# A message-passing layer on 50,000 nodes: the sum of two products moves from GpSimd to VectorE

## The chip, the cores and the metric

The kernel runs on one core of one Trainium2 chip. A core has TensorE (PE), VectorE (DVE), ScalarE (ACT), GpSimd (POOL) and SyncE (SP), each with its own instruction queue; they order their work among each other by semaphores. The metric is the device time of one launch in microseconds. 

## The reference

Each of 50,000 nodes has 160 values: 64 scalars and 32 vectors of three components. They are normalised (mean and variance over the 160 values) and clipped at zero, which gives `h`. Each of 50,000 edges has a source node, a destination node and 32 values (8 scalars, 8 vectors). An edge takes the row `h[dst]`, forms a tensor product with its edge values, multiplies by `Wm`, and the message is summed at the node `src`:

```
xs, xv = _split(x, MUL0_N, MUL1_N)
es, ev = _split(e, MUL0_E, MUL1_E)
s1 = jnp.einsum('ea,eb,abc->ec', xs, es, W1) * (1.0 / np.sqrt(MUL0_N * MUL0_E))
s2 = jnp.einsum('eai,ebi,abc->ec', xv, ev, W2) * (1.0 / (np.sqrt(3.0) * np.sqrt(MUL1_N * MUL1_E)))
out_s = (s1 + s2) * inv_sqrt2
v1 = jnp.einsum('ea,ebi,abc->eci', xs, ev, W3) * (1.0 / np.sqrt(MUL0_N * MUL1_E))
v2 = jnp.einsum('eai,eb,abc->eci', xv, es, W4) * (1.0 / np.sqrt(MUL1_N * MUL0_E))
out_v = (v1 + v2) * inv_sqrt2
...
messages = tp @ Wm + bm
agg = jax.ops.segment_sum(messages, row, num_segments=N_NODES)
upd = jnp.concatenate([node_features, agg], axis=-1) @ Wu + bu
return node_features + upd
```

The layer adds its input `x` to that. In `s2` the product of the vectors is summed over the three components `i`. That sum over `i` is where the change is made: the products of the first and the second component can be added before they are multiplied by `W2`, since both meet the same weights.

## The kernel before

There are two passes. The node pass (about the first 380 us) takes nodes in tiles of 512, computes `h`, stores it in `h_dram`, and stores `x` plus the node's own part of the update in the output. It also transposes the edge values into `et_dram`. The change does not touch it.

The edge pass takes the edges in `NB` = 98 blocks of 512 (4 x 128). `k` is the block and `q` = `k` mod 2 its half of the double buffers `hg`, `et`, `operand`, `prod`, `same`, `dd_s` and `row_slot`. For one block:

- GpSimd gathers 4 x 128 rows of `h_dram` by destination into `hg` (`gather`, line 459), two blocks ahead.
- TensorE transposes them (`rows_to_columns`, line 920). ScalarE copies the result to `ht_raw` and on to `operand`; SyncE copies further parts of `ht_raw` to `operand` by 12 DMAs of 64 KB (line 394).
- TensorE replicates the edge values over partitions (`replicate`, line 940) into PSUM, in four steps: `ES` (edge scalars) and `EV0`, `EV1`, `EV2` (first, second and third vector component).
- VectorE multiplies `operand` by these, one step after another, into `prod` (`products`): `ES` as one product of 5120 columns (line 784), each `EV` step as two of 1024 (line 789: node vectors by edge vectors; line 791: node scalars by edge vectors). Between `ES` and `EV0` it compares the edges' owners (`owners`, line 804), and between `EV0` and `EV1` it writes the row numbers of the block before (`row_numbers`, line 820).
- The products of line 789 for the first and for the second component are added, in place, onto the first (`add_products`, line 488). Before the change GpSimd does this.
- TensorE contracts the products with the weights (`contract`, line 953 above all), one block later than VectorE makes them. Its last eight matmuls read the sum and wait for `s_vsum`. Then it makes messages from them (`messages`, lines 997 to 1009), and ScalarE copies these to `dd_s` (line 619).
- GpSimd scatters the 4 x 128 messages onto the output rows with an adding DMA (`scatter`, line 469).

The order of each engine's work is the order in which the code is written; nothing reorders it. GpSimd's queue in block `k` holds, in this order: the two additions of block `k-1`; waits for the transposes of block `k`, for `dst_slot` and for the row numbers; and then four times a gather for block `k+2` and a scatter of block `k-2`. Since scatters add to rows that earlier ones may have touched, the first and the third scatter of a block wait until all scatters issued before them have landed:

```
if t in (0, 2):
    wait(s_mdc, k * 4 + 3 + t // 2)
    if after(k, 1) or t > 0:
        wait(s_scat, k * (G * 16) + t * 16)
```

TensorE's block `k` is: transposes of `k+1`, contraction of `k-1`, replication `EV0` and `EV1` of `k`, messages of `k-1`, replication `EV2` of `k`, the rest of the messages, replication `ES` of `k+1`. SyncE waits at the head of each block for all products of two blocks earlier (line 384) and then loads `et` (96 KB) and `src_rep` (256 KB).

Of the kernel before, what the change touches and what calls it, by code (L numbers as in the profile page):

```python
# [7 lines left out]
ALU = mybir.AluOpType  # L8
# [15 lines left out]
NB = T // G  # L24
# [21 lines left out]
STEPS = 4  # L46
ES, EV0, EV1, EV2 = range(STEPS)
# [3 lines left out]
FIRST = [sum(CHUNKS[v] for v in range(u)) for u in range(STEPS)]  # L51
# [33 lines left out]
def after(k, n):  # L85

    return not isinstance(k, int) or k >= n
# [18 lines left out]
def tp_message_passing(nc, x, src, dst, src_rows, e, w1, w2, w3, w4, wm, bm, wu, bu, out):  # L106
    ctx = ExitStack()
    with ctx:
        def sb(name, shape, dt):
            return ctx.enter_context(nc.sbuf_tensor(name, shape, dt))  # L110

        def sem(name):
            return ctx.enter_context(nc.semaphore(name))
# [43 lines left out]
        prod = sb("prod", [P, 2, PRODUCTS, W], F32)  # L157
# [91 lines left out]
        s_prod = sem("products_ready")  # L249
        s_vsum = sem("vector_products_added")  # L250
# [159 lines left out]
        def _(pool):  # L410
# [22 lines left out]
            def wait(s, value):  # L433


                pool.wait_ge(s, value)
                pool.sem_inc(s_passed, 1)
# [42 lines left out]
            for q in range(RING2):  # L480
                pool.wait_ge(s_bst[q], 16 * (NB // RING))

            def add_products(k, q, h):

                if h == 0:
                    wait(s_prod, k * STEPS + EV1 + 1)
                to = prod[:, q, FIRST[EV0] + h, :]
                pool.tensor_tensor(to, to, prod[:, q, FIRST[EV1] + h, :], ALU.add).then_inc(s_vsum, 1)  # L488

            def edge_block(k, q, with_gather=True):  # L490

                if after(k, 1) and (with_gather or k <= NB):
                    for h in range(2):
                        add_products(k - 1, 1 - q, h)
                if with_gather:
                    wait(s_aux, k * AUX + V_ROWS + 1)
                    wait(s_dslot, k + 3)
                if after(k, 2):
                    wait(s_rows, k - 1)
                for t in range(G):  # L500
                    if with_gather:
                        gather(k + 2, q, t)
                    if after(k, 2):
                        scatter(k - 2, q, t)

            for k in range(4):
                edge_block(k, k % 2)
            with pool.Fori(2, NB // 2 - 1) as i:
                for q in range(2):
                    edge_block(i * 2 + q, q)  # L510
# [163 lines left out]
        def _(dve):  # L674
            v = nc.vector
# [92 lines left out]
            def products(k, q, c, u):  # L768
# [22 lines left out]
                    last = v.tensor_tensor(prod[:, q, f + 2:f + 4, :], op[:, Y3:Y3 + 2, :], banks, ALU.mult)  # L791
                last.then_inc(s_prod, 1)

            def owners(k, q, c):


                dve.wait_ge(s_srl[q], (c + 1) * 16)
                dve.wait_ge(s_mslot, k + 1)
                if after(k, 2):
                    dve.wait_ge(s_md, (k - 2) * 4 + 4)  # L800
                for t in range(G):
                    odd = t % 2
                    hits = same[:, q, t // 2, odd:2 * odd + 1, :].rearrange("p a b -> p (a b)")
                    last = v.scalar_tensor_tensor(out=hits, in0=src_rep[:, q, P * (t - odd):P * (t + 1)],
                                                  scalar=srcf_slot[:, q, 0, t:t + 1],
                                                  in1=upto[:, 1 - odd:2, :].rearrange("p a b -> p (a b)"),
                                                  op0=ALU.is_equal, op1=ALU.mult, accum_out=count[:, t:t + 1])
                last.then_inc(s_count, 1)
                dve.wait_ge(s_count, k + 1)
                v.scalar_tensor_tensor(out=shift[:, :], in0=count[:, :], scalar=1.5, in1=srcf_slot[:, q, 1, :],  # L810
                                       op0=ALU.is_gt, op1=ALU.mult).then_inc(s_shift, 1)
                dve.wait_ge(s_shift, k + 1)
                v.tensor_tensor(row_f[:, q, :], shift[:, :], srcf_slot[:, q, 0, :], ALU.add).then_inc(s_same, 1)
# [8 lines left out]
            def edge_block(k, q, c):  # L822
                products(k, q, c, ES)
                owners(k, q, c)
                products(k, q, c, EV0)
                if after(k, 1):
                    row_numbers(k - 1, 1 - q)
                products(k, q, c, EV1)
                products(k, q, c, EV2)

            def split_bias():

# [22 lines left out]
        def _(pe):  # L855
# [93 lines left out]
            def contract(k, q, final=False):  # L949

                def to_s(half, w, x, start=False, stop=False):
                    for c in range(2):
                        r = mm(tp_s[half][c], w[:, V0 * c:V0 * (c + 1)], x, start=start, stop=stop)  # L953
                    return r

                pe.wait_ge(s_prod, k * STEPS + ES + 1)
                if final:
                    pe.wait_ge(s_tp, k * 2)
                else:
                    pe.wait_ge(s_auxc, (k + 1) * COPIES + Y3_B)  # L960
                e = prod[:, q, FIRST[ES]:FIRST[ES] + 10, :].rearrange("p (j n) w -> p j n w", j=2)
                y = [prod[:, q, FIRST[EV[i3]] + 2:FIRST[EV[i3]] + 4, :] for i3 in range(3)]
                d = [prod[:, q, FIRST[EV[i3]]:FIRST[EV[i3]] + 2, :] for i3 in range(3)]

                to_s(0, w1c[:, 0, 0, :], e[:, 0, 0, :], start=True)
                for i3 in range(2):
                    mm(tp_v[i3], w4c[:, 0, :], e[:, 0, 2 + i3, :], start=True, stop=False)
                to_s(0, w1c[:, 0, 1, :], e[:, 0, 1, :])
                for i3 in range(2):
                    mm(tp_v[i3], w4c[:, 1, :], e[:, 1, 2 + i3, :], start=False, stop=False)  # L970
                for j in range(2):
                    mm(tp_v2[j], w4c[:, j, :], e[:, j, 4, :], start=True, stop=False)
                to_s(1, w1c[:, 1, 0, :], e[:, 1, 0, :], start=True)
                to_s(0, w1c[:, 1, 1, :], e[:, 1, 1, :])
                pe.wait_ge(s_prod, k * STEPS + EV2 + 1)
                for i3 in range(2):
                    mm(tp_v[i3], sum_b[:, :], y[i3][:, 0, :], start=False, stop=False)
                for j in range(2):
                    mm(tp_v2[j], sum_b[:, :], y[2][:, j, :], start=False, stop=True)
                to_s(1, w2c[:, 0, :], d[2][:, 0, :])  # L980
                to_s(0, w2c[:, 1, :], d[2][:, 1, :])
                for i3 in range(2):
                    mm(tp_v[i3], sum_b[:, :], y[i3][:, 1, :], start=False, stop=True)
                pe.wait_ge(s_vsum, (k + 1) * 2)
                to_s(0, w2c[:, 0, :], d[0][:, 0, :], stop=True)
                to_s(1, w2c[:, 1, :], d[0][:, 1, :], stop=True).then_inc(s_contr, 1)

# [98 lines left out]
```

## Time and profile before

| what | value |
|---|---|
| time, median of 3 runs | 2072.17 us (2070.93 to 2072.47) |
| the profiled execution's own time | 2071.15 us |
| its span | 2069.4 us |
| mean granted TensorE clock | 0.958 of full |
| edge pass | from about 385 us to the end |

The span is from the first to the last instruction that the profiler recorded; the time also holds what lies around it, here 1.75 us. The rows that follow further down name instructions by line, engine, operation and `out<-in` with the kernel's own buffer names. "[idle before <-releaser]" is the time for which the engine had nothing to execute ahead of an instruction, and what ended it; "issue" means that nothing the profile shows was waited for. A DMA that GpSimd issues appears as `DMA_INDIRECT` on POOL for as long as GpSimd takes to issue it; its landing comes later and shows only in the chain of waits or as a releaser.

### The profile page before, as it was taken

Reading aid. Unit: us, or ns where it says so; the run is one execution under the profiler, and the core shown is the slowest. Engines: PE = TensorE matmul, PEld = TensorE weight load, DVE = VectorE, ACT = ScalarE, POOL = GpSimd, SP = SyncE. Lnnn points to the kernel's source line nnn. Section 1 sums busy time; section 2 is a strip of 40 time slices with the busy share of each in tenths; the row PEclk is TensorE's granted clock in tenths of the full one; section 3 lists DMA queues with packets and bytes.
Section 4 is the critical chain, followed back from the end, with each engine's and each line's share of the span. In section 5 each row is a group of like instructions: output and inputs, shape, how many; then the busy total and the mean of one; then the engine's idle time right before and its main releaser. Section 6 shows DMA issues by size and latency. Waiting matters only on the chain.

```text
span 2069.4 us, 44724 instructions
## 1 busy us (share of the span) xinstructions
PE 1825.2 (88%) x13148; PEld 1081.0 (52%) x13148; DVE 1717.0 (83%) x3276; ACT 1275.2 (62%) x2554; POOL 1454.1 (70%) x1490
## 2 busy tenths in 40 slices
PE   6999999698988988889988989889888899898985
PEld 5888888444444444444444444444444444444443
DVE  7899999398887888888888887888888888888794
ACT  5777777566566666666666566666665566566662
POOL 4455555357777777777777777777777777777775
PEclk9999999799999999999999999999999999999998
DMA  5999999545554555555555555555555555555452
GB/s 174 343 342 314 315 312 301 160 99 107 105 113 100 117 106 108 109 104 111 105 105 107 105 112 102 112 110 108 106 109 109 105 105 107 108 110 105 101 116 34
DMA packets 198776, 290.84 MB, mean 141 GB/s; under 512 B 40834, under 2 KB 123309, under 8 KB 198747
## 3 DMA queue, kind: packets, MB, share of 16 engines
q1 hardware_dynamic: 123256, 226.13, 35.4%
q0 software_dynamic: 75264, 64.28, 22.5%
q8 instruction: 12, 0.20, 0.0%
q14 instruction: 18, 0.14, 0.0%
q10 hardware_dynamic: 226, 0.10, 0.0%
HBM read 107.10 MB, written 106.17 MB: 103 GB/s over the span
## 4 chain that ended last, share of the span: by engine, by line
PE 33%; DMA 18%; issue 17%; POOL 15%; ACT 10%; DVE 3%; SPq 1%; POOLq 1%; ACTq 0%; DVEq 0%
DMA out_rows<-dd_s,row_slot 12%; PE ps L953 11%; POOL out_rows L469 6%; DMA hg<-h_dram,dst_slot 5%; POOL prod L488 5%; POOL hg L459 5%; PE ps L865 3%; PE ps L920 3%; ACT prod L535 3%; PE ps L940 2%; ACT htb L544 2%; PE ps L1004 2%; PE ps L1003 2%; PE ps L867 2%; ACT et_w L548 2%
## 5 line engine op out<-in xcount | busy, mean ns | idle before, releaser
L469 POOL DMA_INDIRECT out_rows<-dd_s,row_slot x392 | 626.5, 1598 | 277.3 <-DMA out_rows<-dd_s,row_slot 164.2
L789 DVE TENSOR_TENSOR prod<-operand,ps 128x1024 f32<-128x1024 f32 x294 | 357.9, 1217 | 246.2 <-PE ps L940 235.7
L784 DVE TENSOR_TENSOR prod<-operand,ps 128x5120 f32<-128x5120 f32 x98 | 537.6, 5485 | 22.9 <-DMA operand<-ht_raw 22.9
L459 POOL DMA_INDIRECT hg<-h_dram,dst_slot x392 | 389.9, 995 | 125.5 <-issue 112.4
L953 PE MATMUL ps<-prod,w1c 128*32 128x512 f32 x1568 | 400.1, 657 | 0.0
L791 DVE TENSOR_TENSOR prod<-operand,ps 128x1024 f32<-128x1024 f32 x294 | 357.3, 1215 | 0.0
L488 POOL TENSOR_TENSOR prod<-prod 128x512 f32<-128x512 f32 x196 | 300.1, 1828 | 21.4 <-DVE prod L791 21.4
L920 PE MATMUL ps<-ident,hg 128*128 128x128 f32 x784 | 122.3, 306 | 177.9 <-DMA hg<-h_dram,dst_slot 177.8
L953 PE MATMUL ps<-prod,w2c 128*32 128x512 f32 x1568 | 268.9, 592 | 0.0
L603 ACT ACTIVATE operand<-ht_raw 32x512 f32<-32x512 f32 x392 | 245.7, 627 | 5.9
L592 ACT ACTIVATE operand<-ps 32x512 f32<-32x512 f32 x392 | 231.8, 591 | 5.9
L940 PE MATMUL ps<-et,rep 96*128 96x512 bf16 x784 | 221.7, 385 | 12.1 <-DVE prod L784 9.2
L586 ACT ACTIVATE ht_raw<-ps 128x512 f32<-128x512 f32 x98 | 58.6, 598 | 280.5 <-PE ps L920 265.4
L920 PEld LDWEIGHTS ps<-ident,hg 128*128 128x128 f32 x784 | 97.2, 155 | 223.3 <-issue 197.6
L619 ACT ACTIVATE m_s<-ps 128x320 f32<-128x320 f32 x196 | 85.8, 438 | 183.3 <-PE ps L1004 167.0
L883 PE MATMUL ps<-wta,hta 128*128 128x160 f32 x784 | 177.1, 308 | 0.0
L953 PEld LDWEIGHTS ps<-prod,w1c 128*32 128x32 f32 x1568 | 89.8, 119 | 159.8 <-issue 159.8
L884 PE MATMUL ps<-wtb,htb 128*128 128x160 f32 x784 | 171.4, 300 | 0.0
L1004 PE MATMUL ps<-wfb,tp 128*128 128x160 f32 x784 | 170.5, 299 | 0.0
L1003 PE MATMUL ps<-wfa,tp 128*128 128x160 f32 x784 | 170.5, 299 | 0.0
L940 PEld LDWEIGHTS ps<-et,rep 96*128 96x128 bf16 x784 | 60.7, 98 | 198.0 <-issue 155.6
L627 ACT ACTIVATE tp<-ps 128x512 f32<-128x512 f32 x196 | 106.4, 594 | 74.7 <-PE ps L953 67.0
(129 smaller groups left out, 3845.7 us busy)
## 6 DMA issues: line engine op xcount, KB each, us to landing
operand<-ht_raw SPq DMA_DIRECT2D x1176, 64.0 KB
h_dram<-prod SPq DMA_DIRECT2D x49, 640.0 KB, 5.3
out_rows<-prod SPq DMA_DIRECT2D x49, 640.0 KB, 3.6
src_rep<-srcf_dram SPq DMA_DIRECT2D x98, 256.0 KB
prod<-in_x SPq DMA_DIRECT2D x27, 640.0 KB, 7.1
prod<-in_x SPq DMA_DIRECT2D x22, 560.0 KB, 5.1
et_dram<-et_w SPq DMA_DIRECT2D x49, 192.0 KB, 5.4
et<-et_dram SPq DMA_DIRECT2D x98, 96.0 KB, 2.0
```

Source lines behind the costliest of these rows:

```text
L459: pool.indirect_dma_start(out=hg[:, q, t, :], out_offset=None, in_=h_dram, in_offset=bass.IndirectOffsetOnAxis(ap=dst_slot[:, q, t:t + 1], ...
L469: pool.indirect_dma_start(out=out, out_offset=bass.IndirectOffsetOnAxis(ap=row_slot[:, q, t:t + 1], axis=0), in_=dd_s[:, q, t, :], in_offs ...
L488: pool.tensor_tensor(to, to, prod[:, q, FIRST[EV1] + h, :], ALU.add).then_inc(s_vsum, 1)
L592: last = nc.scalar.activation(operand[V0 * r:V0 * (r + 1), q, XV + 2, :], ps[P - V0:P, 7, :], ACT.Copy)
L603: last = nc.scalar.activation(operand[V0 * r:V0 * (r + 1), q, XV + 1, :], ht_raw[S0 + V0:P, :], ACT.Copy)
L784: last = v.tensor_tensor(prod[:, q, f:f + 10, :].rearrange("p (j n) w -> p j n w", j=2), op[:, None, XS:XS + 5, :].to_broadcast(shape), ba ...
L789: v.tensor_tensor(prod[:, q, f:f + 2, :], op[:, XV + i3:XV + i3 + 1, :].to_broadcast([P, 2, W]), banks, ALU.mult)
L791: last = v.tensor_tensor(prod[:, q, f + 2:f + 4, :], op[:, Y3:Y3 + 2, :], banks, ALU.mult)
L920: r = nc.tensor.transpose(ps[:, bank, P * t:P * (t + 1)], hg[:, q, t, at:at + P], ident[:, :])
L940: last = mm(banks[:, j, :], rep[:, r, :], et[:, q, :], start=True, stop=True)
L953: r = mm(tp_s[half][c], w[:, V0 * c:V0 * (c + 1)], x, start=start, stop=stop)
L1003: mm(o, tp[:, 0, P * t:P * (t + 1)], wfa[:, :], start=False, stop=False)
```

## The change

GpSimd's two additions of 512 columns per block are taken out, and VectorE does one of 1024 columns at the end of its block, after the products of `EV2`. `s_vsum` now counts one per block, and TensorE's wait in `contract` is changed accordingly. GpSimd in the edge pass keeps only gathers and scatters; with its additions goes its wait for the products of the block before.

```diff
--- before.py
+++ after.py
@@ -480,18 +480,8 @@
             for q in range(RING2):
                 pool.wait_ge(s_bst[q], 16 * (NB // RING))
 
-            def add_products(k, q, h):
-
-                if h == 0:
-                    wait(s_prod, k * STEPS + EV1 + 1)
-                to = prod[:, q, FIRST[EV0] + h, :]
-                pool.tensor_tensor(to, to, prod[:, q, FIRST[EV1] + h, :], ALU.add).then_inc(s_vsum, 1)
-
             def edge_block(k, q, with_gather=True):
 
-                if after(k, 1) and (with_gather or k <= NB):
-                    for h in range(2):
-                        add_products(k - 1, 1 - q, h)
                 if with_gather:
                     wait(s_aux, k * AUX + V_ROWS + 1)
                     wait(s_dslot, k + 3)
@@ -791,6 +781,12 @@
                     last = v.tensor_tensor(prod[:, q, f + 2:f + 4, :], op[:, Y3:Y3 + 2, :], banks, ALU.mult)
                 last.then_inc(s_prod, 1)
 
+            def add_products(k, q):
+
+                dve.wait_ge(s_prod, k * STEPS + EV1 + 1)
+                to = prod[:, q, FIRST[EV0]:FIRST[EV0] + 2, :]
+                v.tensor_tensor(to, to, prod[:, q, FIRST[EV1]:FIRST[EV1] + 2, :], ALU.add).then_inc(s_vsum, 1)
+
             def owners(k, q, c):
 
 
@@ -827,6 +823,7 @@
                     row_numbers(k - 1, 1 - q)
                 products(k, q, c, EV1)
                 products(k, q, c, EV2)
+                add_products(k, q)
 
             def split_bias():
 
@@ -981,7 +978,7 @@
                 to_s(0, w2c[:, 1, :], d[2][:, 1, :])
                 for i3 in range(2):
                     mm(tp_v[i3], sum_b[:, :], y[i3][:, 1, :], start=False, stop=True)
-                pe.wait_ge(s_vsum, (k + 1) * 2)
+                pe.wait_ge(s_vsum, k + 1)
                 to_s(0, w2c[:, 0, :], d[0][:, 0, :], stop=True)
                 to_s(1, w2c[:, 1, :], d[0][:, 1, :], stop=True).then_inc(s_contr, 1)
```

On GpSimd, before, from the last gather and scatter of one block to the first two of the next (`hg` gathered rows, `dd_s` messages, `out_rows` the output, `prod` the products):

```order
L459 DMA hg<-h_dram,dst_slot 128x160
L469 DMA out_rows<-dd_s,row_slot 50256x160
L488 TENSOR_TENSOR prod<-prod 128x512 x2
L459 DMA hg<-h_dram,dst_slot 128x160
L469 DMA out_rows<-dd_s,row_slot 50256x160
L459 DMA hg<-h_dram,dst_slot 128x160
L469 DMA out_rows<-dd_s,row_slot 50256x160
```

After, at the same place:

```order
L459 DMA hg<-h_dram,dst_slot 128x160
L469 DMA out_rows<-dd_s,row_slot 50256x160
L459 DMA hg<-h_dram,dst_slot 128x160
L469 DMA out_rows<-dd_s,row_slot 50256x160
L459 DMA hg<-h_dram,dst_slot 128x160
L469 DMA out_rows<-dd_s,row_slot 50256x160
L459 DMA hg<-h_dram,dst_slot 128x160
```

The additions between the fourth scatter of a block and the first gather of the next are gone; the transfers keep their order.

On VectorE, before, from the products of `EV1` to the large product of the next block:

```order
L789 TENSOR_TENSOR prod<-operand,ps 128x1024
L791 TENSOR_TENSOR prod<-operand,ps 128x1024
L769 REGISTER_ALU
L789 TENSOR_TENSOR prod<-operand,ps 128x1024
L791 TENSOR_TENSOR prod<-operand,ps 128x1024
L769 ISA
L773 ISA
L774 REGISTER_ALU
L784 TENSOR_TENSOR prod<-operand,ps 128x5120
```

After (lines 779, 781 and 774 are the former 789, 791 and 784, and 788 is the addition; `REGISTER_ALU` and `ISA` rows belong to waits):

```order
L779 TENSOR_TENSOR prod<-operand,ps 128x1024
L781 TENSOR_TENSOR prod<-operand,ps 128x1024
L759 REGISTER_ALU
L779 TENSOR_TENSOR prod<-operand,ps 128x1024
L781 TENSOR_TENSOR prod<-operand,ps 128x1024
L788 TENSOR_TENSOR prod<-prod 128x1024
L759 ISA
L763 ISA
L764 REGISTER_ALU
L774 TENSOR_TENSOR prod<-operand,ps 128x5120
```

An addition of 1024 columns stands between the last product of a block and the next block's large product; everything that follows on VectorE's queue stands behind it.

## Rows read from the trace of the kernel before

**Rows 1.** The page, part 1: busy time of each engine, share of the span, instructions.
```profile
PE 1825.2 (88%) x13148; PEld 1081.0 (52%) x13148; DVE 1717.0 (83%) x3276; ACT 1275.2 (62%) x2554; POOL 1454.1 (70%) x1490
```

**Rows 2.** The page, part 4: shares of the chain of waits by line.
```profile
DMA out_rows<-dd_s,row_slot 12%; PE ps L953 11%; POOL out_rows L469 6%; DMA hg<-h_dram,dst_slot 5%; POOL prod L488 5%; POOL hg L459 5%; PE ps L865 3%; PE ps L920 3%; ACT prod L535 3%; PE ps L940 2%; ACT htb L544 2%; PE ps L1004 2%; PE ps L1003 2%; PE ps L867 2%; ACT et_w L548 2%
```

**Rows 3.** Groups by line, GpSimd, 438.7 to 2015: xcount, busy us, mean ns, idle before.
```profile
L469 POOL DMA_INDIRECT out_rows<-dd_s,row_slot x376 | 601.6, 1600 | 260.0 <-DMA out_rows<-dd_s,row_slot 149.7 <-issue 106.7 <-ACT dst_slot L568 2.1
L459 POOL DMA_INDIRECT hg<-h_dram,dst_slot x375 | 373.5, 996 | 100.8 <-issue 93.1 <-DMA out_rows<-dd_s,row_slot 3.5 <-DVE prod L791 2.1
L488 POOL TENSOR_TENSOR prod<-prod 128x512 f32<-128x512 f32 x188 | 289.5, 1846 | 0.7 <-DVE prod L791 0.7
```

**Rows 4.** Timeline, GpSimd, first and last blocks: start us, duration us, instruction, [idle before].
```profile
438.72 1.64 POOL L469 DMA_INDIRECT out_rows<-dd_s,row_slot  x1 [0.30 <-issue]
...
2010.10 1.59 POOL L469 DMA_INDIRECT out_rows<-dd_s,row_slot  x1 [0.30 <-issue]
...
2015.05 1.57 POOL L469 DMA_INDIRECT out_rows<-dd_s,row_slot  x1 [0.79 <-DMA out_rows<-dd_s,row_slot]
...
2023.45 1.56 POOL L469 DMA_INDIRECT out_rows<-dd_s,row_slot  x1 [0.30 <-issue]
...
2027.73 1.56 POOL L469 DMA_INDIRECT out_rows<-dd_s,row_slot  x1 [0.17 <-issue]
...
2038.42 2.52 POOL L488 TENSOR_TENSOR prod<-prod 128x512 f32<-128x512 f32 x2 [1.20 <-DVE prod L791]
```

**Rows 5.** Timeline, GpSimd, one block.
```profile
1205.03 1.59 POOL L469 DMA_INDIRECT out_rows<-dd_s,row_slot  x1 [0.30 <-issue]
1206.09 3.09 POOL L488 TENSOR_TENSOR prod<-prod 128x512 f32<-128x512 f32 x2
1209.34 0.99 POOL L459 DMA_INDIRECT hg<-h_dram,dst_slot  x1 [0.16 <-DMA out_rows<-dd_s,row_slot]
1210.63 1.59 POOL L469 DMA_INDIRECT out_rows<-dd_s,row_slot  x1 [0.30 <-issue]
...
1213.83 1.59 POOL L469 DMA_INDIRECT out_rows<-dd_s,row_slot  x1 [0.30 <-issue]
...
1218.41 1.59 POOL L469 DMA_INDIRECT out_rows<-dd_s,row_slot  x1 [1.69 <-DMA out_rows<-dd_s,row_slot]
```

**Rows 6.** Waits of the whole run: us in total, times, longest us.
```profile
PE ps L920 <- DMA hg<-h_dram,dst_slot: 177.8, 86, 8.6
```

**Rows 7.** Chain of waits, two stretches: start us, us, piece.
```profile
936.83 5.30 DMA out_rows<-dd_s,row_slot
...
1205.03 4.23 DMA out_rows<-dd_s,row_slot
```

**Rows 8.** Timeline, ScalarE, messages of block 0 copied.
```profile
433.94 0.44 ACT L619 ACTIVATE dd_s<-ps 128x320 f32<-128x320 f32 x1
```

**Rows 9.** Timeline, VectorE, two large products and one vector product.
```profile
422.76 5.49 DVE L784 TENSOR_TENSOR prod<-operand,ps 128x5120 f32<-128x5120 f32 x1
...
436.78 5.48 DVE L784 TENSOR_TENSOR prod<-operand,ps 128x5120 f32<-128x5120 f32 x1
...
1264.42 1.22 DVE L789 TENSOR_TENSOR prod<-operand,ps 128x1024 f32<-128x1024 f32 x1 [2.53 <-PE ps L940]
1265.56 1.22 DVE L791 TENSOR_TENSOR prod<-operand,ps 128x1024 f32<-128x1024 f32 x1
```

**Rows 10.** Line 804, the owner comparison: ns min/median/max; then its wide form, busy, mean.
```profile
L804 DVE SCALAR_TENSOR_TENSOR same<-src_rep,srcf_slot,upto x392: 339/434/544, 411.7 to 2032.6; 128x128 f32<-128x128 f32 x196
...
L804 DVE SCALAR_TENSOR_TENSOR same<-src_rep,srcf_slot,upto 128x256 f32<-128x256 f32 x196 | 94.7, 483 | 0.0
```

**Rows 11.** Timeline, TensorE, head of three blocks, [idle before].
```profile
1206.72 1.09 PE L920 MATMUL ps<-ident,hg 128*128 128x128 f32 x8 [2.71 <-DMA hg<-h_dram,dst_slot]
...
1223.05 1.09 PE L920 MATMUL ps<-ident,hg 128*128 128x128 f32 x8 [0.22 <-DMA hg<-h_dram,dst_slot]
...
1239.89 0.33 PE L920 MATMUL ps<-ident,hg 128*128 128x128 f32 x1 [2.52 <-DMA hg<-h_dram,dst_slot]
```

## The prediction

> **What bounds the kernel now.** I read the busy shares first. TensorE is busy 88% of the span, VectorE 83%, GpSimd 70% [rows 1], so a reader would suspect TensorE. The chain of waits says otherwise: its costliest line is the landing of scatters, 12%, ahead of TensorE's costliest, 11%, and GpSimd's scatters, additions and gathers follow with 6%, 5% and 5% [rows 2]. So I went to the queue that issues them. In the stretch from the first scatter to the last gather, 1576 us long, GpSimd spent 601.6 us on the scatters, 373.5 us on the gathers and 289.5 us on the additions, and before the scatters it stood idle 149.7 us for earlier scatters to land; another 199.8 us of "issue" (106.7 and 93.1) are the 0.3 us steps between its transfers [rows 3]. These make 1614 us of 1576 (the additions' records overlap the transfer ahead of them by about 0.5 us): GpSimd is never free. It is a loop on its own, and it sets the pace.
>
> The period of that loop: the first scatter of edge block 0 starts at 438.72, that of block 94 at 2015.05 [rows 4], so 1576.33 / 94 = 16.77 us per block. One block of it, from the timeline [rows 5]: first scatter 1210.63, second 1213.83 (3.20 later), third 1218.41 (4.58 later: it had to wait for the first two to land); the fourth follows the third as the second does the first. Then come the additions. From the fourth scatter of the block before, 1205.03, to the next first scatter, 1210.63, it is 5.60 us: 1.06 to the additions' start, 3.09 of them, 0.16, a gather of 1.00 and 0.3. Sum 16.58; some blocks take longer, hence 16.77.
>
> The others follow it. TensorE waits at the head of a block for gathered rows, 177.8 us in 86 waits over the run [rows 6], and VectorE waits for what TensorE replicates after that.
>
> **The change, part by part.**
> 1. GpSimd loses 196 additions, one pair per block. Taking the pair away would let the first scatter start 0.3 + 1.00 + 0.3 + 1.59 = 3.2 us after the fourth, as inside a pair. But a wait becomes next: the first scatter also waits until all scatters of the block before have landed. So the 5.60 us become landing of the fourth scatter plus about 0.8 us. Bounds: the pair second to third, where only that wait counts, took 4.58. The same pair fourth to first has one clean case, at the end of the gathers, where no gather follows and the additions were over in time: 2010.10 to 2015.05, 4.95 us, the last 0.79 of it marked as waiting for the landing [rows 4]. In the chain of waits the fourth scatter's landing is at 4.23 us, which with 0.8 gives 5.0; a late one took 5.30, which would give 6.1 [rows 7]. I take 4.95, the row of the very same place. Saved: 5.60 - 4.95 = 0.65 us per block, times 94 = 61 us. Ends: 4.58, as second to third, gives 1.02 x 94 = 96 us; a landing half way between 4.23 and 5.30 gives 5.57 and so nearly nothing, 3 us.
> 2. GpSimd's first block starts earlier. Now its chain starts after the additions of block 1, which waited for VectorE; the first scatter is at 438.72 [rows 4]. Without them it waits for the first messages to be copied, which ended at 433.94 + 0.44 = 434.38 [rows 8], and that copy itself moves about 1.1 us later, because VectorE has one addition more ahead of it. So about 435.7: 3 us earlier. Ends 0 and 4.
> 3. At the end the last pair of additions waited 1.20 us for VectorE's products, and the scatters behind it waited with it [rows 4]. Saved: about 1 us.
> 4. VectorE gains 98 additions of 1024 columns. None with both inputs in SBUF and this width is in the trace. Below: the products of the same width take 1.22 us and follow each other closer (1264.42 to 1265.56; 1.14 here) [rows 9]. Above: the owner comparison, which reads SBUF twice, takes 483 ns for 256 columns [rows 10]; a column more costs (5.49 - 1.22) us / 4096 = 1.04 ns, by the large product and the small one [rows 9], so 483 + 768 x 1.04 = 1.28 us. I take 1.14 of advance. Its own wait is for products that were finished two instructions earlier, so it costs nothing. Queued behind it is the next block's large product, and all of VectorE's block moves with that.
>    Where VectorE is held by nobody a block takes 436.78 - 422.76 = 14.02 us [rows 9]. With the addition 15.16, or 15.3 at the upper bound. That is below the new GpSimd period of 16.77 - 0.65 = 16.12. The cover is VectorE's idle time before its first vector product, 2.53 us in the block shown [rows 9]. It shrinks to about 0.7 (2.53 less 0.65 less 1.14); were it gone, each further 0.1 us on VectorE would cost 9.8 us in the run.
> 5. TensorE's last wait in the contraction now counts one addition instead of two. The addition ends on VectorE just before the next large product, several us before TensorE gets to it. No cost and no gain.
>
> TensorE too must fit into 16.12. From 1223.05 to 1239.89 is 16.84, less a wait of 2.52 = 14.3 us of own work. After a longer wait it is more: from 1206.72 to 1223.05 is 16.33, less 0.22 = 16.1 [rows 11]. So even its slow blocks just fit, and its average of the two, 15.2, does.
>
> Sum: 61 + 3 + 1 = 65 us. The profiled execution took 2071.15 us (span 2069.4 and 1.75 around it), which gives 2006; the median shown is 1.0 us above it, so I forecast 2007.
>
> One rule speaks against item 4. The owner comparison stays between 339 and 544 ns in all its 392 runs [rows 10], though it reads SBUF twice and GpSimd issues transfers most of the time. The Trainium skill (SBUF — State Buffer, Who interferes with whom) says that a VectorE instruction with two SBUF inputs and a GpSimd instruction that reads SBUF take the same read interface, and that the second to start is blocked until the first is done. By the rule an addition that starts behind a scatter's issue could be held for the rest of it. The trace has no sign of that for a transfer's issue, so the sum leaves it out; it is the third rival below.
>
> **The rivals.**
> - The landing decides less than I think. If the fourth scatter lands like the second, the pair takes 4.58 and the saving is 96 + 4 = 100 us: 1972. If it even lands as in the tail (2023.45 to 2027.73, 4.28) [rows 4], GpSimd's loop is 1.32 us shorter, 15.45, and VectorE's 15.2 to 15.3 is next: 2072 - 124 - 4 = 1944. For it: the second scatter's landing has as much traffic beside it. Against it: the only clean case of this place, 4.95.
> - The landing gets later and takes the place of the additions. The fourth scatter goes out just as SyncE starts the next block's loads, of 96 and 256 KB. VectorE's end of block, which releases these, moves against the scatter when the period changes. Were it late (5.30, so 6.1 to the next) in half of the blocks and 4.95 in the others, the mean is 5.53: 0.07 x 94 + 4 = 11 us, 2061. For it: that late landing exists. Against it: it is rare on the chain.
> - Slower: VectorE becomes the bound. If each addition is held behind a scatter's issue of 1.59 us [rows 5], it takes up to 1.28 + 1.59 = 2.87 us; VectorE's block is 14.02 + 2.87 = 16.89, 0.12 more than today's 16.77, and 98 x 0.12 = 12 us: 2084. It decides from 2.75 us per addition (16.77 - 14.02); below it the run gets no slower. Against it: the 544 ns maximum above, and that issues cover only part of the time.
> - The change does not do what it says: nothing else keeps the additions on GpSimd, so I give this nothing.
>
> **How the numbers follow.** Forecast case, 4.95 give or take 0.25 us, 1983 to 2031: 0.60. Landing as the second scatter's or shorter: 0.17. Late landing, little gained: 0.14, of which 0.04 within 0.2% (4 us) of before and 0.02 beyond it on the slow side. VectorE bound and slower: 0.04. Slower or equal for a reason I don't see: 0.05, of which 0.02 equal. Below the line of 0.2%, about what a measurement of this kernel can tell, are 0.02 + 0.04 + 0.03 = 0.09, equal 0.06, faster 0.85. The range should leave out two in ten: 1974 cuts the shortest landings, 2046 the late ones. Steps 2 and 3 move it by at most 4 us.
>
> **What would show it.** Right: no additions on GpSimd; its first scatter starts 4.9 to 5.0 us after the fourth and is marked as waiting for the landing; the wait per block for landings about doubles, from 149.7 us in 94 blocks; the additions on VectorE take 1.2 us; VectorE's idle time before its first vector product falls to under 1 us; TensorE still waits for gathered rows, less than 177.8 us. Wrong: VectorE without idle time in a block, which would make it the bound; a fourth scatter landing at 3.8 us (more gain) or above 4.7 (less); additions longer than 1.3 us; TensorE blocks of over 16.1 us without a wait for gathered rows.

## The result, and the profile after

The changed kernel takes 1960.22 us, median of 4 runs (1950.26 to 1967.33), beside 2071.73 us of the kernel before: a ratio of 0.9458 (95% interval 0.9406 to 0.9511). In a later session it took 1950.22 (1946.58 to 1955.13), ratio 0.9414 (0.9388 to 0.9440). The prediction said 2007, with a range of 1974 to 2046, so the change is right in sign and too small in size: 65 us were forecast and 111 to 121 came. The profiled execution took 1953.65 us (span 1951.8), with a mean granted clock of 0.984 beside 0.958 before. No run separates what that clock gave TensorE; the normal block, as shown below, is not paced by TensorE.

The page of the changed kernel, part 1 (busy us, share of the span, instructions) and part 4 (shares of the chain of waits, by engine and by line), to be read beside [rows 1, 2]; lines 774, 779 and 781 are the former 784, 789 and 791:

```profile
PE 1788.4 (92%) x13148; PEld 1063.3 (54%) x13148; DVE 1823.4 (93%) x3374; ACT 1275.8 (65%) x2554; POOL 1222.6 (63%) x1294
...
PE 22%; DVE 20%; DMA 19%; issue 17%; ACT 10%; POOL 9%; SPq 1%; POOLq 1%; DVEq 1%; ACTq 0%
DMA out_rows<-dd_s,row_slot 15%; DVE prod L774 9%; PE ps L950 5%; POOL out_rows L469 5%; POOL hg L459 4%; DVE prod L781 4%; PE ps L862 3%; ACT prod L525 3%; DMA hg<-h_dram,dst_slot 3%; ACT htb L534 3%; PE ps L937 2%; ACT et_w L538 2%; PE ps L864 2%; DVE same L800 2%; DVE prod L779 2%
```

VectorE has gone from 83% to 93%, and its large product is now the second line of the chain, where before it was not among the fifteen shown. How tightly it runs is seen in its timeline, from the addition (788) of one block to that of the next (start us, duration us, instruction):

```profile
650.62 1.22 DVE L788 TENSOR_TENSOR prod<-prod 128x1024 f32<-128x1024 f32 x1
651.76 5.48 DVE L774 TENSOR_TENSOR prod<-operand,ps 128x5120 f32<-128x5120 f32 x1
659.02 1.22 DVE L779 TENSOR_TENSOR prod<-operand,ps 128x1024 f32<-128x1024 f32 x1
...
665.88 1.22 DVE L788 TENSOR_TENSOR prod<-prod 128x1024 f32<-128x1024 f32 x1
667.02 5.48 DVE L774 TENSOR_TENSOR prod<-operand,ps 128x5120 f32<-128x5120 f32 x1
```

There is no bracket, that is no idle time, ahead of the product at 659.02, where the kernel before waited 2.53 us [rows 9]. The large products are 15.26 us apart. That is 14.02 us of old work [rows 9], 1.14 for the addition (650.62 to 651.76) and 0.1 that the rows leave open. By the starts of all 98 large products, 86 of the 97 steps are within 0.1 us of 15.26; the mean is 15.51, since a few steps are up to 5.6 us longer. In the kernel before the mean was 16.70. The difference, 1.19 x 97 = 115 us, is all of the gain but 2 us:

```profile
L774 DVE TENSOR_TENSOR prod<-operand,ps x98: 5473/5480/5489, 405.6 to 1910.3; 128x5120 f32<-128x5120 f32 x98
```

(First and last start; before, 406.3 and 2026.3.) The waits of the whole run (us in total, times, longest) have changed to:

```profile
POOL out_rows L469 <- DMA out_rows<-dd_s,row_slot: 274.6, 170, 3.3
...
PE ps L917 <- DMA hg<-h_dram,dst_slot: 78.5, 69, 8.6
...
DVE prod L779 <- PE ps L937: 22.3, 10, 5.6
```

TensorE's waits for gathered rows are less than half of [rows 6]. GpSimd now waits for landings twice in a block. One block of its timeline, SyncE's load of `src_rep` beside it:

```profile
625.43 1.59 POOL L469 DMA_INDIRECT out_rows<-dd_s,row_slot  x1 [0.30 <-issue]
...
630.05 1.59 POOL L469 DMA_INDIRECT out_rows<-dd_s,row_slot  x1 [1.74 <-DMA out_rows<-dd_s,row_slot]
...
633.25 1.59 POOL L469 DMA_INDIRECT out_rows<-dd_s,row_slot  x1 [0.31 <-issue]
...
636.13 0.34 SPq L386 DMA_DIRECT2D src_rep<-srcf_dram  x1
...
637.52 1.59 POOL L469 DMA_INDIRECT out_rows<-dd_s,row_slot  x1 [1.40 <-DMA out_rows<-dd_s,row_slot]
```

From the fourth scatter (633.25) to the next first one (637.52) it is 4.27 us. The prediction had put 4.95 here. Inside a pair the step is 3.19 to 3.20 us, and from the second scatter to the third (625.43 to 630.05) it is 4.62. So GpSimd's block is 3.19 + 4.62 + 3.20 + 4.27 = 15.28 us, level with VectorE's 15.26. Which of the two holds the pace, and why the landing became shorter, is what the experiments are for.

### The profile page after: what moved, and what is told of

The parts are those of the page before. It is cut to its first block, busy times and chain, and to the rows that moved or that the text cites. A ratio compares the mean times of both kernels' runs of the same rounds, so it can differ in the third digit from the quotient of the medians.

```text
span 1951.8 us, 44434 instructions
## 1 busy us (share of the span) xinstructions
PE 1788.4 (92%) x13148; PEld 1063.3 (54%) x13148; DVE 1823.4 (93%) x3374; ACT 1275.8 (65%) x2554; POOL 1222.6 (63%) x1294
## 4 chain that ended last, share of the span: by engine, by line
PE 22%; DVE 20%; DMA 19%; issue 17%; ACT 10%; POOL 9%; SPq 1%; POOLq 1%; DVEq 1%; ACTq 0%
DMA out_rows<-dd_s,row_slot 15%; DVE prod L774 9%; PE ps L950 5%; POOL out_rows L469 5%; POOL hg L459 4%; DVE prod L781 4%; PE ps L862 3%; ACT prod L525 3%; DMA hg<-h_dram,dst_slot 3%; ACT htb L534 3%; PE ps L937 2%; ACT et_w L538 2%; PE ps L864 2%; DVE same L800 2%; DVE prod L779 2%
## 5 line engine op out<-in xcount | busy, mean ns | idle before, releaser
L459 POOL DMA_INDIRECT hg<-h_dram,dst_slot x392 | 406.6, 1037 | 166.3 <-issue 122.1
L950 PE MATMUL ps<-prod,w1c 128*32 128x512 f32 x1568 | 361.9, 604 | 0.0
L937 PE MATMUL ps<-et,rep 96*128 96x512 bf16 x784 | 227.6, 385 | 32.1 <-DVE prod L774 23.4
L917 PE MATMUL ps<-ident,hg 128*128 128x128 f32 x784 | 111.9, 288 | 79.0 <-DMA hg<-h_dram,dst_slot 78.5
L937 PEld LDWEIGHTS ps<-et,rep 96*128 96x128 bf16 x784 | 53.2, 97 | 237.0 <-issue 93.0
L950 PEld LDWEIGHTS ps<-prod,w1c 128*32 128x32 f32 x1568 | 83.7, 111 | 139.0 <-issue 138.8
L917 PEld LDWEIGHTS ps<-ident,hg 128*128 128x128 f32 x784 | 90.0, 146 | 122.8 <-issue 72.1
L600 ACT ACTIVATE operand<-ps 128x512 f32<-128x512 f32 x196 | 106.4, 595 | 63.0 <-PE ps L928 63.0
L800 DVE SCALAR_TENSOR_TENSOR same<-src_rep,srcf_slot,upto 128x128 f32<-128x128 f32 (+1 forms) x392 | 140.6, 414 | 0.0
```

The lines of the kernel that those rows point to most:

```text
L459: pool.indirect_dma_start(out=hg[:, q, t, :], out_offset=None, in_=h_dram, in_offset=bass.IndirectOffsetOnAxis(ap=dst_slot[:, q, t:t + 1], ...
L917: r = nc.tensor.transpose(ps[:, bank, P * t:P * (t + 1)], hg[:, q, t, at:at + P], ident[:, :])
L937: last = mm(banks[:, j, :], rep[:, r, :], et[:, q, :], start=True, stop=True)
```

## The experiments

Three theories of the pace. **V**: VectorE alone sets it; GpSimd has room. **P**: GpSimd's chain of scatters sets it and VectorE follows. **VP**: VectorE's 15.26 and GpSimd's 15.28 happen to meet, and GpSimd's lack of reserve makes the few long blocks. And one of the landing: **L**: the fourth scatter lands late when SyncE's 256 KB load of `src_rep` is under way; VectorE's addition has moved the two apart.

**1. The reference again** (a_ref: the changed kernel, unchanged).

> The changed kernel again, as the reference for the other runs on this chip. 1950 to 1967 us, as in its four runs so far; VectorE's large products start 15.26 us apart in nearly nine blocks of ten, whatever the total time is. If the spread of 17 us comes from blocks that are longer, VectorE's idle time before its vector products differs between a short and a long run, and the 15.26 does not.

1950.22 us. In the profiled execution 83 of the last 95 steps are within 0.1 us of 15.26, as in the first one. Where the spread between runs comes from stays open, as the long runs (1967 us) have no trace.

**2. No addition at all** (no_add).

```diff
                 products(k, q, c, EV2)
-                add_products(k, q)
...
-                pe.wait_ge(s_vsum, k + 1)
```

> The changed kernel with VectorE's addition left out too (the second component's part is missing from the output; TensorE doesn't wait for it). VectorE's own work is then about 14.1 us per block. Theory V (VectorE alone sets the new pace, GpSimd has room): the pace falls to TensorE's 14.3 us, 97 x 1.2 = 116 us less, about 1845. Theory VP (GpSimd's chain of scatters is at nearly the same 15.25 us: 2 x 3.19 + 4.59 + 4.30): only the longer blocks go, 97 x 0.25 = 24 us less, about 1930, and TensorE waits for gathered rows again.

2000.05 us (1995.31 to 2006.83), ratio 0.9647 (0.9622 to 0.9672). Both expectations failed, and so did the sign: taking 98 additions off the busiest engine made the kernel 50 us *slower* than with them. The step of the large products is 16.03 us on average, and VectorE has idle time again, 167.8 us in 80 waits. The waits, and one block with its landing from the chain of waits (the last line):

```profile
POOL out_rows L469 <- DMA out_rows<-dd_s,row_slot: 353.5, 180, 3.7
DVE prod L779 <- PE ps L936: 167.8, 80, 7.3
PE ps L916 <- DMA hg<-h_dram,dst_slot: 142.4, 82, 8.6
...
1223.55 1.59 POOL L469 DMA_INDIRECT out_rows<-dd_s,row_slot  x1 [0.30 <-issue]
1223.65 0.34 SPq L386 DMA_DIRECT2D src_rep<-srcf_dram  x1
...
1228.72 1.76 POOL L469 DMA_INDIRECT out_rows<-dd_s,row_slot  x1 [2.29 <-DMA out_rows<-dd_s,row_slot]
...
1223.55 4.33 DMA out_rows<-dd_s,row_slot
```

In this block the load goes out 0.10 us after the fourth scatter (over all blocks about 1 us in the median), the scatter lands after 4.33 us, and the next one starts 5.17 us after it. Over all blocks the median of that step is 5.03. In the changed kernel the load went out 2.88 us after the scatter (633.25, 636.13), which landed 0.56 us later:

```profile
633.25 3.44 DMA out_rows<-dd_s,row_slot
```

The block of no_add is nearly the block that the prediction described (4.95 and 16.12 us), and it came without VectorE's addition.

The records of all fourth scatters show the same. Where the load starts 0 to 1.2 us after the scatter, the landing takes 4.54 us on average here (42 blocks) and 4.34 in the kernel before (50 blocks); where it starts 2 to 4 us after it, 3.42 and 3.46.

**3. The load moved** (no_add_late, after_late). SyncE issues the load behind its twelve operand copies instead of ahead of them.

```diff
                     load_et(k, q)
                     replicate_operands(k, q)
+                    load_rep(k, q)
```

(`load_rep` is the load of `src_rep`, taken out of `load_et`.)

> no_add (no addition on any engine, the second component's part is missing from the output) with SyncE's 256 KB load of src_rep issued behind its twelve operand copies instead of ahead of them. no_add ran at 2000 us, slower than with the addition, and its fourth scatter landed after 4.14 us on average instead of 3.56. Theory L (the landing is long when that load is under way at the same time, and VectorE's addition had moved the load away from it): the fourth scatter lands in about 3.45 us, fourth to first takes 4.3 us, GpSimd's block 15.3, so about 2000 - 97 x 0.7 = 1930 us. Rival: the landing depends on something else that VectorE's pace changes (TensorE, the gathers): still 4.1 us and about 2000. If the load now meets the second scatter, second to third grows from 4.63 and takes part of the gain back.

1953.59 us: 46 of the 50 us of experiment 2 are gained back, from the place of one DMA in SyncE's queue. The row of the load, then the fourth scatter and the first of the next block:

```profile
1218.44 0.44 SPq L388 DMA_DIRECT2D src_rep<-srcf_dram  x1
...
1222.61 1.59 POOL L474 DMA_INDIRECT out_rows<-dd_s,row_slot  x1 [0.30 <-ACT dst_slot L563]
...
1227.13 1.59 POOL L474 DMA_INDIRECT out_rows<-dd_s,row_slot  x1 [1.63 <-DMA out_rows<-dd_s,row_slot]
```

4.52 us here, 4.38 in the median. The second scatter did not pay: second to third stays at 4.62. Theory L holds in direction; 1930 was too low, as 4.38 is still above 4.3 and long blocks stay. This run also measures GpSimd's chain by itself: VectorE has no addition here and waits 127.7 us for TensorE, and yet the step of the large products is 15.52 us on average, as long as the changed kernel's 15.51. Taking the addition away gains nothing even with the load out of the way, which speaks against theory V.

> The changed kernel with that load moved in the same way. VectorE stays at 15.26 us per block. Theory L: the fourth scatter's landings of 4 to 5.2 us disappear and with them the longer blocks, 97 x 0.2 = 20 us less than 1950, about 1930. Rival (the longer blocks come from transfers that are held behind VectorE's addition): 1950 as before. Does the second scatter pay instead, it can be slower than 1950.

1953.25 us, ratio 0.9419 beside 0.9414: no gain. The late landings are gone (the longest of the fourth scatter, 5.2 us in a_ref, is now 4.3), and the long blocks are not. They have another source.

**4. The same in the kernel before** (before_late).

> The kernel before, with the 256 KB load of src_rep behind the twelve operand copies. Theory L: the fourth scatter's landing, 4.06 us on average, falls to about 3.5, but GpSimd's additions and the gather cover it, fourth to first stays 5.6 us and the time stays at 2072 give or take 5. Rival: the landing stays at 4.06, and then the load is not its cause.

2073.56 us, ratio 0.9998 (0.9988 to 1.0007). The fourth scatter's landing, worked out from all its records, falls from about 4.05 us on average to about 3.5, and the step from fourth to first stays at 5.60: additions and gather cover it. So the load lengthens the landing in the kernel before as well, and costs nothing there.

**5. A second addition on VectorE** (add_twice).

```diff
                 v.tensor_tensor(to, to, prod[:, q, FIRST[EV1]:FIRST[EV1] + 2, :], ALU.add).then_inc(s_vsum, 1)
+                over = prod[:, q, FIRST[EV1]:FIRST[EV1] + 2, :]
+                v.tensor_tensor(over, over, prod[:, q, FIRST[EV1] + 2:FIRST[EV1] + 4, :], ALU.add).then_inc(s_twice, 1)
```

> VectorE does a second addition of the same size behind the first, onto products that nobody reads later. Theory V or VP: VectorE's block becomes 15.26 + 1.13 = 16.39 us, GpSimd then has room for every landing and no block is longer: 97 x (16.39 - 15.50) = 86 us more, about 2040. Theory P (GpSimd's chain sets the pace and VectorE only follows): less than 50 us more.

2044.31 us (2043.39 to 2045.09), 94 us more than a_ref, with 86 expected. The step is 16.41, and 94 of 95 are within 0.1 of it. VectorE is a bound of the changed kernel: the normal block is longer by the whole second addition (16.41 - 15.26 = 1.15 us). Times 97 that is 112 us; 94 came, since the long blocks are gone. GpSimd has 1.15 us more per block here, so this is what VP says.

**6. Additions on GpSimd as well** (pool_too): VectorE's stays, and GpSimd again adds a pair of 512 columns at the head of its block.

```diff
+            def add_pair(k, q, h):
+                if h == 0:
+                    wait(s_vsum, k + 1)
+                over = prod[:, q, FIRST[EV1] + h, :]
+                pool.tensor_tensor(over, over, prod[:, q, FIRST[EV2] + h, :], ALU.add).then_inc(s_pair, 1)
```

> VectorE's addition stays, and GpSimd again does a pair of additions of the old size at the old place, onto products that nobody reads later. If GpSimd's queue alone set the pace of the kernel before, this runs at 16.8 us per block, as before: 2072 give or take 15 us. If the gain of the change came from anything on TensorE or VectorE (an earlier sum, say), it stays well below 2050.

2129.63 us, ratio 1.0284 (1.0261 to 1.0307): the gain is gone, which points to GpSimd's queue; but it is 59 us above the kernel before in the same session (2070.98), which neither expectation held. The edit adds waits of its own (VectorE's on `s_pair` is not shown above, nor is the call at the head of the block): GpSimd's pair waits for VectorE's addition, at the end of VectorE's block, and stood idle for it 77.7 us in 48 waits, more than the 59. A clean repetition of the old pace it is not.

```profile
POOL prod L489 <- DVE prod L800: 77.7, 48, 13.8
```

**7. Scatters in pairs** (pairs: on the changed kernel; pairs_before: on the kernel before). Each pair of scatters is issued back to back, and its two gathers behind it, into the time in which GpSimd would wait for the pair to land.

```diff
-                for t in range(G):
-                    if with_gather:
-                        gather(k + 2, q, t)
-                    if after(k, 2):
-                        scatter(k - 2, q, t)
+                for p in range(2):
+                    if after(k, 2):
+                        for t in (2 * p, 2 * p + 1):
+                            scatter(k - 2, q, t)
+                    if with_gather:
+                        for t in (2 * p, 2 * p + 1):
+                            gather(k + 2, q, t)
```

> The changed kernel, with each pair of scatters issued back to back and the two gathers behind it, into the time in which GpSimd waits for the pair to land. GpSimd's block is then 2 x (1.89 + 4.5) = 12.8 us instead of 15.3. Theory VP (VectorE sets the pace at 15.26 and GpSimd's chain at the same height makes the longer blocks): every block 15.26, 97 x (15.47 - 15.26) = 20 us less than 1950, about 1930. Theory P (GpSimd's chain is the bound): far below, towards 1850.

1931.72 us (1931.32 to 1933.83), ratio 0.9316 (0.9300 to 0.9331). The last 95 steps of the large product are all within 0.1 us of 15.26, and GpSimd waits for landings only 119.2 us instead of 267.8 (first a_ref, then pairs):

```profile
POOL out_rows L469 <- DMA out_rows<-dd_s,row_slot: 267.8, 167, 3.3
...
POOL out_rows L469 <- DMA out_rows<-dd_s,row_slot: 119.2, 93, 3.5
```

That is theory VP. With room on GpSimd the pace is VectorE's 15.26 in every block, which rules out P; and the long blocks go, which V would not give. Both queues were at their limit in the changed kernel, and its long blocks came with a GpSimd chain without reserve.

The new order also moves the load next to the second scatter: in 81 blocks it starts 0 to 1.2 us after it, and that scatter then lands after 5.13 us on average. In pairs_before the load starts 1 to 4 us ahead of it, and the same landing takes 3.53. SyncE's row and the landing from the chain of waits, in pairs:

```profile
1215.96 0.34 SPq L386 DMA_DIRECT2D src_rep<-srcf_dram  x1
...
1215.76 5.59 DMA out_rows<-dd_s,row_slot
```

Here the long landing costs nothing, since VectorE sets the pace.

> The kernel before, additions on GpSimd, with each pair of scatters back to back and its two gathers behind. GpSimd's block is 1.89 + 4.5 + 1.89 + (1.59 + 2 x 1.29 + 2.7) = 15.2 us, VectorE's 14.1, TensorE's 14.3. If only GpSimd's queue matters, about 16.77 - 15.2 = 1.5 us per block less than before, 1925 to 1945: as much as the change itself gives, without touching VectorE.

1937.62 us, ratio 0.9344 (0.9329 to 0.9360), inside the expected 1925 to 1945: a little faster than the change itself (0.9414), with the additions still on GpSimd and VectorE untouched. Its block on GpSimd, first scatter, additions, next first scatter:

```profile
1204.20 1.63 POOL L469 DMA_INDIRECT out_rows<-dd_s,row_slot  x1 [0.17 <-issue]
...
1216.77 2.51 POOL L488 TENSOR_TENSOR prod<-prod 128x512 f32<-128x512 f32 x2
1219.44 1.63 POOL L469 DMA_INDIRECT out_rows<-dd_s,row_slot  x1 [0.17 <-issue]
```

15.24 us, as worked out (15.2).

**8. In pairs, and the addition halved** (pairs_split): 512 columns on VectorE, 512 on GpSimd, each with its own semaphore.

```diff
-                to = prod[:, q, FIRST[EV0]:FIRST[EV0] + 2, :]
-                v.tensor_tensor(to, to, prod[:, q, FIRST[EV1]:FIRST[EV1] + 2, :], ALU.add).then_inc(s_vsum, 1)
+                to = prod[:, q, FIRST[EV0], :]
+                v.tensor_tensor(to, to, prod[:, q, FIRST[EV1], :], ALU.add).then_inc(s_vsum, 1)
...
+                to = prod[:, q, FIRST[EV0] + 1, :]
+                pool.tensor_tensor(to, to, prod[:, q, FIRST[EV1] + 1, :], ALU.add).then_inc(s_vsum2, 1)
```

> As pairs, and half of the addition (512 columns) goes back to GpSimd, half stays on VectorE. VectorE's block is 14.12 + 0.60 = 14.7 us, GpSimd's 12.8 + 1.6 = 14.4, TensorE's 14.3. Theory VP: 97 x 0.75 = 73 us less than 1950, about 1877, faster than every other kernel so far. If additions of VectorE and GpSimd's instructions hold each other up by 0.5 us and more per block, it stays above 1920.

1898.03 us (1894.74 to 1900.03), ratio 0.9153 (0.9138 to 0.9168): the fastest of all, 52 us below a_ref and 34 below pairs, though 21 us above the expected 1877. The page, part 1:

```profile
PE 1768.9 (93%) x13148; PEld 1063.0 (56%) x13148; DVE 1772.2 (94%) x3374; ACT 1275.1 (67%) x2554; POOL 1346.2 (71%) x1392
```

The step is 14.90 us on average, 0.2 above the 14.7 expected, which is 19 of the 21 us; VectorE still shows waits for TensorE, 14.0 us in 35. What makes up the rest stays open.

**9. What holds a transfer's issue** (sbuf_add, psum_add). In the changed kernel some gathers and scatters take far longer to issue than before; all 26 gathers over 1.3 us and scatters over 1.85 us start during VectorE's addition. From its timeline, VectorE's addition and a gather that starts inside it:

```profile
757.44 1.22 DVE L788 TENSOR_TENSOR prod<-prod 128x1024 f32<-128x1024 f32 x1
757.56 1.97 POOL L459 DMA_INDIRECT hg<-h_dram,dst_slot  x1 [0.30 <-issue]
```

1.97 us instead of 0.99. psum_add puts in the place of the addition an instruction as long whose second input is in PSUM; so that TensorE doesn't write these banks too early, `EV2`'s products are announced after it, in both kernels.

```diff
-                v.tensor_tensor(to, to, prod[:, q, FIRST[EV1]:FIRST[EV1] + 2, :], ALU.add).then_inc(s_prod, 1)
+                v.tensor_tensor(to, prod[:, q, FIRST[EV1]:FIRST[EV1] + 2, :], pair_of(EV2), ALU.mult).then_inc(s_prod, 1)
```

> The changed kernel, but the products of the third component are announced only after VectorE's addition (one semaphore fewer, everything behind them 1.13 us later). It is the reference for psum_add: both inputs of the addition in SBUF. As in the changed kernel some gathers that start during the addition take up to 2.0 us instead of 0.99 and some scatters up to 2.5 instead of 1.59. About 1950, or somewhat more for the later announcement.

> The same with a multiplication of an SBUF by a PSUM input in place of the addition (the second component's part of the output is wrong), as long and at the same place. Theory H (a transfer's issue on GpSimd is held behind a VectorE instruction that reads SBUF twice): no gather longer than 1.25 us and no scatter longer than 1.85 us starts during it, and the longer blocks get fewer, 5 to 20 us less than sbuf_add. Rival (any VectorE instruction, or the semaphores at this place, slow the issue): the long gathers and scatters stay.

sbuf_add took 1945.01 us, ratio 0.9374 (0.9358 to 0.9390), and psum_add 1940.60, ratio 0.9357 (0.9342 to 0.9373). The later announcement was expected to cost nothing or a little; sbuf_add is instead slightly faster than a_ref (0.9374 beside 0.9414), and why was not tested. The gathers' durations (ns, minimum/median/maximum), first of sbuf_add:

```profile
L459 POOL DMA_INDIRECT hg<-h_dram,dst_slot x392: 940/993/1979, 389.0 to 1882.7; - x196
```

and of psum_add:

```profile
L459 POOL DMA_INDIRECT hg<-h_dram,dst_slot x392: 940/992/1232, 387.1 to 1878.5; - x196
```

Theory H holds for the durations: with a PSUM input no gather is longer than 1.23 us and no scatter longer than 1.84. Of the gathers that start during the instruction itself, 61 in psum_add, none takes more than 1.01 us. For the time the theory hardly holds: 4 us less where 5 to 20 were expected, with intervals that overlap. That the time lost at the issue was mostly time that GpSimd would have waited for a landing anyway is likely, but not shown.

## Why the prediction missed

**What bounds the kernel before: right.** GpSimd's queue was the bound. Reordering that queue alone (pairs_before) gave 6.6%, with the additions where they were. Giving the pair back to it (experiment 6) removed the gain too, but with waits of its own, so it is the weaker sign.

**Step 1, the term that failed.** The prediction put 4.95 us between the fourth scatter and the next first one, and 0.65 us of gain per block. Measured: 4.27 in the block shown, against 5.60 before, so 1.33 us that GpSimd could have saved per block. The block on average got 1.19 us shorter (16.70 to 15.51), since the normal block then met VectorE's 15.26 and a few were longer. 0.54 us more than forecast, times 97, is 52 us; the forecast was 47 us too high beside 1960 and 57 beside 1950.

The reason lies in the row that was chosen as the clean one. SyncE's rows beside it, from the trace of the kernel before:

```profile
2009.90 0.34 SPq L385 DMA_DIRECT2D et<-et_dram  x1
2010.43 0.34 SPq L386 DMA_DIRECT2D src_rep<-srcf_dram  x1
```

The scatter at 2010.10 [rows 4] had SyncE's 256 KB load 0.33 us behind it, and took 4.95 to the next. The one at 2023.45 [rows 4] had no load beside it, as the loads were over, and took 4.28. The prediction took 4.28 for a landing, but the scatter at 2027.73 has no wait for one (0.17, "issue"): the additions ahead of it set the 4.28, and the landing was over by then. So that row bounds the landing from above. Both rows stood in the prediction; the second was read as the tail and not as the case without the load. It also had no operand copies beside it; that the load is what counts is shown by experiments 3 and 4. What had to be asked of 4.95 was: when will the load go out, once the pace has changed? It waits for the end of VectorE's products of a block (SyncE's wait at line 384 of the kernel before), and the load of `et` ahead of it starts 0.66 us after that end, before and after the change alike. With the addition in each of VectorE's blocks these ends fall later against GpSimd's scatters, and the load comes 2.9 us behind the fourth scatter in the median in place of 0.4.

**Step 4, VectorE's addition.** The size was right: 1.14 us of advance, 1.21 to 1.27 us of duration. But the sum put the addition at nothing, since VectorE's idle time was to cover it, and that was wrong both ways. VectorE did become a bound, at 15.26 (14.02 + 1.14 had been given as 15.16), not with 0.7 us of idle time left but with none. And the addition had a use that the sum didn't know: without it (no_add) the kernel is 50 us slower, 46 of them by the place of the load.

**Steps 2 and 3**, 3 and 1 us for start and end, are small and were not tested alone; the first scatter does start earlier, at 436.0 instead of 438.72, 2.7 us, by the first start of line 469. Of this 0.7 us came before the edge blocks began (first large product at 405.6 instead of 406.3).

**Step 5 and TensorE's 14.3 to 16.1 us.** TensorE shows no wait for the addition (line 788) in the changed kernel. Its blocks fit.

**The rivals.** The shortest landing of the first one, with VectorE next and 1944 us, is what happened, in its mechanism and nearly in its number (1950 to 1960). That its price came out so close is partly luck, as its 4.28 was no landing. It shared a chance of 0.17 with a milder case. The range ended at 1974, which left it out. The slow rival, VectorE held behind a scatter's issue, didn't occur: the additions take 1.21 to 1.27 us in all 98 cases. But the rule of the Trainium skill (SBUF — State Buffer, Who interferes with whom) that stood beside it did apply, the other way round: GpSimd's issue is held by VectorE's addition, up to 1 us (1.97 instead of 0.99 for a gather). The prediction had looked only at VectorE's durations.

## What to carry to other kernels

When a wait is uncovered, its length is a measured number only together with what else was running then. Look in the trace for the transfers that overlapped it, find what releases them, and ask where they will fall at the new pace; if one near row is long and another short, find what differs between them before choosing. A queue that alternates short transfers with waits for their landing can often be put in a better order: here the two gathers of a pair, moved into the landing's wait, gave 6.6% without moving any work. And where two engines end up level, little is gained by relieving one: with the load moved, taking VectorE's addition away gained nothing (1953.25 us with it, 1953.59 without), and the split addition was run only together with the new order of the queue, where GpSimd had room (1932 to 1898 us).

## What the runs showed of the hardware

- An accumulating scatter of 128 rows, the fourth of its block, landed about 3.4 us after its start when a 256 KB broadcast load on SyncE's queue started 2 to 4 us after it (3.44 at 633.25; 3.46 on average in the kernel before). With the load started 0 to 1.2 us after it the average was 4.34 us in the kernel before (3.9 to 5.4) and 4.54 without the addition. Moving the load brought the average over all blocks from about 4.05 to about 3.5 in the kernel before.
- A transfer that GpSimd issues was held when it started during VectorE's addition of 1024 columns, both inputs in SBUF: 1.97 us instead of 0.99 for a gather, and not when one of the inputs was in PSUM (maximum 1.23). VectorE's instruction was not held by the issue (1.21 to 1.27 us in 98). The Trainium skill (SBUF — State Buffer, Who interferes with whom) has VectorE's second SBUF input and GpSimd's SBUF reads share one read interface, which is an exclusive lock, so that the order of issue decides who is blocked; the runs agree for GpSimd as the second, and show no case for VectorE as the second, though some 70 of the 98 additions started during an issue.
- Less work on the busiest engine made the kernel slower by 50 us (1950 to 2000), and 46 of these came back when another queue's load was moved (1954).
